# Program order, PSUM banks and first loads of an eight-core block of FFN, state-space mixer and FFN are changed

### What is the reference?

```python
x = x + 0.5 * ffn(layernorm(x))      # [16, 256, 256] float32
x = x + mamba(layernorm(x))          # W_in, conv of 4 taps, SiLU, scan over time, gate, RMS norm, W_out
x = x + 0.5 * ffn(layernorm(x))      # the same weights again

def ffn(x):                          # two experts, the better one by the gate's score
    e = argmax(softmax(x @ Wg.T))
    out0 = gelu(x @ W0a.T + b0a) @ W0b.T + b0b
    out1 = relu(x @ W1a.T + b1a) @ W1b.T + b1b
    return where(e == 0, out0, out1)

def step(h, inp):                    # the mixer's state, 8 heads of 64, 16 states
    h = h * exp(dt * A) + (dt * x_t) * B_t
    return h, h @ C_t                # dt = softplus(dt + dt_bias)
```

### What was edited?

Identity, the first quarter of the first-layer weights and the parameters are issued by ScalarE. The gate's weights come as one row, VectorE subtracts the two gate rows in it, a matmul with ones spreads the difference to all partitions, and ScalarE copies it out. The fourfold identity that the scans read is made by GpSimd from the single one. The warm-up has 31 matmuls ahead of the first transposes and 9 behind them (19 and 4 before). The call lists of all compute engines have the same other calls in another order, and all fills of the eight banks are dealt anew. The lists are cut here to their first parts and to the second sequence's softplus steps.

```diff
-K_TRI = K_ID + 4 * P
+K_TRI = K_ID + P
...
-        ident, ident4 = cst[:, K_ID:K_ID + P], cst[:, K_ID:K_ID + 4 * P]
+        ident = cst[:, K_ID:K_ID + P]
+        ident4 = sb("ident4", 4 * P)[:, :]
         bo, bias_row = sb("bo", NEXP * D), sb("bias_row", NEXP * D, F32R)
         ones_rows = sb("ones_rows", P, F32R)
-        wgr = sb("wgr", NEXP * D)
-        gprod = [wgr[:, D:2 * D], sb("gprod", D)[:, :]]
-        ones = sb("ones", 1)
+        wg_row, wgr = sb("gprod", NEXP * D), sb("wgr", D)
+        gprod = [wg_row[:, t * D:(t + 1) * D] for t in range(TPS)]
+        ones, ones_row = sb("ones", 1), sb("ones_row", P)
...
+            g.memset(ones_row[0:1, :], 1.0).then_inc(ones_set, 1)
...
+        def act_first_loads(a):
+
+            a.dma_start(cst[:, 0:P], consts[:, 0:P]).then_inc(s_id, 16)
+            a.dma_start(st_wa[:, 0:n_wa // NPAIR], wa[:, 0:n_wa // NPAIR]).then_inc(s_wa[0], 16)
+            a.dma_start(prm[:, :], params).then_inc(s_prm, 16)
...
-        def pool_gate(g):
-
-            g.wait_ge(s_wg, 16)
-            g.tensor_tensor(wgr[:, 0:D], wgr[:, 0:D], wgr[:, D:2 * D], ALU.subtract).then_inc(gate_set, 1)
+        def dve_gate_row(v):
+
+            v.wait_ge(s_wg, 16)
+            v.tensor_tensor(wg_row[0:1, 0:D], wg_row[0:1, 0:D], wg_row[0:1, D:2 * D], ALU.subtract).then_inc(gate_row_set, 1)
+
+        def pe_gate_rows(pe):
+
+            dst, done = fill(pe, "WG")
+            pe.wait_ge(ones_set, 4)
+            pe.wait_ge(gate_row_set, 1)
+            pe.matmul(dst[:, 0:D], ones_row[0:1, :], wg_row[0:1, 0:D], start=True, stop=True).then_inc(done, 1)
+
+        def act_gate_rows(a):
+            src, done = filled(a, "WG")
+            a.activation(wgr[:, :], src[:, 0:D], ACT.Copy).then_inc(done, 1)
+
+        def pool_ident4(g):
+
+            g.wait_ge(s_id, 16)
+            g.tensor_copy(ident4.rearrange("p (h n) -> p h n", h=4),
+                          ident.unsqueeze(1).broadcast_to([P, 4, P])).then_inc(ident4_set, 1)
...
         def dve_scan(v, s, c, half):
...
+            v.wait_ge(ident4_set, 1)
...
             for t in range(TPS):
                 sp.dma_start(X[:, t, :], xv[t]).then_inc(s_x[t], 16)
-            sp.dma_start(st_wa[:, 0:pair], wa[:, 0:pair]).then_inc(s_wa[0], 16)
-            sp.dma_start(cst[:, 0:P], consts[:, 0:P]).then_inc(s_id, 16)
+            sp.dma_start(wg_row[0:1, :], wg).then_inc(s_wg, 16)
             sp.dma_start(st_wa[:, pair:2 * pair], wa[:, pair:2 * pair]).then_inc(s_wa[1], 16)
-            sp.dma_start(prm[:, :], params).then_inc(s_prm, 16)
             for n in range(TPS, NTILE):
                 sp.dma_start(X[:, n, :], xv[n]).then_inc(s_x[n], 16)
             for p in range(2, NPAIR):
                 sp.dma_start(st_wa[:, p * pair:(p + 1) * pair], wa[:, p * pair:(p + 1) * pair]).then_inc(s_wa[p], 16)
-            sp.dma_start(wgr[:, :], wg).then_inc(s_wg, 16)
...
         def _(pe):
-            for n in range(19):
+            for n in range(0, 31):
                 pe_warm(pe, n)
             pe_turn(pe, 0)
-            for n in range(19, 23):
+            for n in range(31, 40):
                 pe_warm(pe, n)
+            pe_gate_rows(pe)
             pe_first(pe, 0, 0)
             pe_first(pe, 0, 1)
+            pe_first(pe, 0, 2)
+            pe_turn(pe, 1)
             pe_first(pe, 0, 3)
-            pe_turn(pe, 1)
-            pe_first(pe, 0, 2)
+            pe_first(pe, 1, 0)
+            pe_first(pe, 1, 1)
             pe_second(pe, 0, 1, 0)
-            pe_first(pe, 1, 0)
-            pe_second(pe, 0, 1, 1)
             pe_second(pe, 0, 0, 0)
             pe_second(pe, 0, 0, 1)
-            pe_first(pe, 1, 1)
-            pe_second(pe, 0, 1, 2)
+            pe_second(pe, 0, 1, 1)
             pe_second(pe, 0, 0, 2)
             pe_second(pe, 0, 0, 3)
+            pe_second(pe, 0, 1, 2)
             pe_second(pe, 0, 1, 3)
-            pe_first(pe, 1, 3)
             pe_second(pe, 1, 0, 0)
             pe_first(pe, 1, 2)
+            pe_first(pe, 1, 3)
             pe_turn(pe, 2)
             pe_second(pe, 1, 1, 0)
+            pe_second(pe, 1, 0, 1)
+            pe_bcdt(pe, 0)
             pe_second(pe, 1, 1, 1)
-            pe_bcdt(pe, 0)
-            pe_second(pe, 1, 0, 1)
             pe_dt(pe, 0)
...
         def _(a):
+            act_first_loads(a)
             act_warm(a)
...
+            act_gate_rows(a)
...
             dve_normed(v, 0)
+            dve_clip(v)
+            dve_gate_row(v)
             dve_wa_lo(v, 0)
-            dve_stats(v, 1, 0)
             dve_xt_lo(v, 0)
             dve_wa_lo(v, 1)
-            dve_wa_lo(v, 2)
+            dve_stats(v, 1, 0)
             dve_stats(v, 1, 1)
-            dve_wa_lo(v, 3)
             dve_moments(v, 1)
             dve_veps(v, 1)
-            dve_gate(v, 0)
-            dve_masks(v, 0)
+            dve_wa_lo(v, 2)
+            dve_wa_lo(v, 3)
             dve_normed(v, 1)
             wb_lo(v, 0)
+            dve_gate(v, 0)
+            dve_xt_lo(v, 1)
             hidden_lo(v, 0, 0)
+            wb_lo(v, 1)
+            dve_masks(v, 0)
             dve_bias_lo(v)
-            wb_lo(v, 1)
             hidden_lo(v, 0, 1)
-            dve_xt_lo(v, 1)
             hidden_lo(v, 0, 2)
-            dve_clip(v)
...
             dve_dt_step(v, 1, 2)
-            dve_state(v, 0)
             dve_dt_step(v, 1, 3)
+            dve_dt_step(v, 1, 4)
+            dve_dt_step(v, 1, 5)
+            dve_dt_step(v, 1, 6)
+            dve_dt_step(v, 1, 7)
+            dve_dt_step(v, 1, 8)
+            dve_dt_step(v, 1, 9)
+            dve_dt_step(v, 1, 10)
             dve_tap(v, 1, 1, 1)
-            dve_dt_step(v, 1, 4)
-            dve_skip(v, 0, 0)
-            dve_tap(v, 1, 0, 3)
-            dve_gated(v, 0, 0)
+            dve_skip(v, 0, 1)
...
             pool_start(g)
+            pool_ident4(g)
             pool_rstd(g, 0)
-            pool_gate(g)
             pool_rstd(g, 1)
             wb_lo(g, 2)
+            pool_wi_lo(g, 0)
             wb_lo(g, 3)
```

More of the change, by code:

```diff
@@ L246, in macaron @@
         wb_hi_done, wb_lo_done = sem("wb_hi_done"), [sem(f"wb_lo{e}_done") for e in range(NEXP)]
-        ones_set, gate_set, wo_scaled = (sem(n) for n in ("ones_set", "gate_set", "wo_scaled"))
+        ones_set, gate_row_set, ident4_set, wo_scaled = (sem(n) for n in (
+            "ones_set", "gate_row_set", "ident4_set", "wo_scaled"))
         bias_cleared, bias_hi_done, bias_set = (sem(n) for n in ("bias_cleared", "bias_hi_done", "bias_set"))
@@ L450, in dve_gate @@
             if j == 0:
-                v.wait_ge(gate_set, 1)
+                emptied(v, "WG")
             else:
@@ L861, in act_cpt @@
             if s == 0:
-                a.wait_ge(ones_set, 4)
+                a.wait_ge(ones_set, 5)
             for q in range(NQ):
@@ L1025, in _ @@
             pe_first(pe, 1, 2)
+            pe_first(pe, 1, 3)
             pe_turn(pe, 2)
             pe_second(pe, 1, 1, 0)
+            pe_second(pe, 1, 0, 1)
+            pe_bcdt(pe, 0)
             pe_second(pe, 1, 1, 1)
-            pe_bcdt(pe, 0)
-            pe_second(pe, 1, 0, 1)
             pe_dt(pe, 0)
-            pe_pair(pe, 0, "X", 0)
+            pe_pair(pe, 0, 'X', 0)
+            pe_second(pe, 1, 0, 2)
             pe_second(pe, 1, 1, 2)
-            pe_second(pe, 1, 0, 2)
+            pe_pair(pe, 0, 'X', 1)
@@ L1049, in _ @@
-            pe_dt(pe, 1)
-            pe_px(pe, 0, 1)
+            pe_sums(pe, 0)
+            pe_decay(pe, 0, 0, 0)
+            pe_decay(pe, 0, 0, 1)
+            pe_decay(pe, 0, 1, 0)
+            pe_bc(pe, 0)
+            pe_turn(pe, 3)
+            pe_pair(pe, 0, 'G', 0)
+            pe_bcdt(pe, 1)
+            pe_pair(pe, 0, 'G', 1)
+            pe_px(pe, 0, 1)
+            pe_px(pe, 0, 0)
+            pe_dt(pe, 1)
+            pe_decay(pe, 0, 1, 1)
             pe_cpt(pe, 0)
-            pe_px(pe, 0, 0)
@@ L1053, in _ @@
-            pe_pair(pe, 1, "X", 1)
+            pe_y(pe, 0, 0)
             pe_state(pe, 0)
-            pe_y(pe, 0, 0)
+            pe_pair(pe, 1, 'X', 0)
+            pe_pair(pe, 1, 'X', 1)
             pe_y(pe, 0, 1)
-            pe_pair(pe, 1, "G", 0)
-            pe_pair(pe, 1, "G", 1)
+            pe_out(pe, 0, 0)
             pe_bc(pe, 1)
+            pe_decay(pe, 1, 0, 1)
             pe_ms(pe, 0, 0)
-            pe_out(pe, 0, 0)
+            pe_decay(pe, 1, 1, 1)
+            pe_sums(pe, 1)
@@ L1062, in _ @@
             pe_ms(pe, 0, 1)
-            pe_sums(pe, 1)
-            pe_decay(pe, 1, 0, 1)
+            pe_decay(pe, 1, 1, 0)
             pe_out(pe, 0, 1)
+            pe_px(pe, 1, 0)
             pe_decay(pe, 1, 0, 0)
-            pe_px(pe, 1, 0)
+            pe_pair(pe, 1, 'G', 1)
+            pe_pair(pe, 1, 'G', 0)
             pe_cpt(pe, 1)
-            pe_decay(pe, 1, 1, 1)
             pe_px(pe, 1, 1)
+            pe_turn(pe, 4)
             pe_state(pe, 1)
-            pe_decay(pe, 1, 1, 0)
@@ L1073, in _ @@
-            pe_turn(pe, 4)
             pe_y(pe, 1, 0)
```

(208 more changed lines are left out.)

33 lines of the change are left out of this document (6 added, 27 removed), and 25 rows, old and new, of the table PSUM_FILLS.

### Where does the old version spend its time?

How to read it: one execution, slowest core, us unless ns; L and a number is a source line. 1 busy time by engine, 2 the same in 40 slices (tenths; PEclk the granted TensorE clock), 3 DMA queues, 4 the chain that set the end, 5 groups by cost and what they waited for, 6 DMA issues and landing times.

```text
span 115.0 us, 2198 instructions; the slowest of 8 cores (112.5 to 115.0 us)
## 1 busy us (share of the span) xinstructions
PE 97.6 (85%) x769; PEld 87.8 (76%) x769; DVE 88.3 (77%) x204; ACT 69.1 (60%) x132; POOL 48.1 (42%) x56
## 2 busy tenths in 40 slices
PE   6809988699698998999864995975999999999990
PEld 4407977699698997898741994854888999999990
DVE  0517899479984699999999999999994796266451
ACT  5007697396976696789579773882447870259500
POOL 5200334099130790665990496764408552000000
PEclk9995899999999999999999999999599999999999
DMA  3899998200000000000000000000000000002002
GB/s 92 84 247 296 322 328 278 119 9 0 0 3 3 6 0 0 0 0 6 0 0 0 0 0 0 9 0 0 3 0 6 0 0 0 0 6 85 6 0 91
DMA packets 2894, 5.74 MB, mean 50 GB/s; under 512 B 450, under 2 KB 1602, under 8 KB 2756
## 3 DMA queue, kind: packets, MB, share of 16 engines
q1 hardware_dynamic: 2884, 5.61, 17.4%
HBM read 5.08 MB, written 0.52 MB: 49 GB/s over the span
## 4 chain that ended last, share of the span: by engine, by line
DVE 34%; PE 31%; DMA 12%; issue 11%; SPq 6%; ACT 3%; POOL 1%; DVEq 0%
PE bank L265 25%; DMA stage_io<-in_win 12%; DVE acc L605 5%; DVE decay L781 4%; PE bank L881 2%; DVE dec L701 2%; DVE dtv L711 2%; DVE hid_lo L501 2%; DVE X L549 2%; DVE eA L673 2%; DVE st L367 2%; ACT acc L589 1%; DVE wgr L456 1%; DVE M L798 1%; DVE dtv L668 1%
## 5 line engine op out<-in xcount | busy, mean ns | idle before, releaser
L265 PE MATMUL bank<-xt_hi,wa_hi 128*128 128x256 f32 x64 | 18.1, 304 | 0.9 <-DVE part L542 0.9
L265 PE MATMUL bank<-wb_hi,hid_hi 128*128 128x256 f32 x64 | 18.2, 284 | 0.3 <-DVE wb_lo L309 0.3
L265 PE MATMUL bank<-wb_lo,hid_hi 128*128 128x256 f32 x64 | 17.9, 279 | 0.0
L488 ACT ACTIVATE hidf<-bank,prm 128x256 f32<-128x256 f32 x32 | 13.3, 469 | 7.5 <-PE bank L265 4.9
L265 PE MATMUL bank<-wb_hi,hid_lo 128*128 128x256 f32 x64 | 17.9, 279 | 0.0
L265 PE MATMUL bank<-xt_hi,wa_lo 128*128 128x256 f32 x64 | 17.2, 290 | 0.0
L265 PEld LDWEIGHTS bank<-xt_hi,wa_hi 128*128 128x128 f32 x64 | 12.9, 202 | 2.2 <-DVE part L542 1.1
L501 DVE TENSOR_TENSOR hid_lo<-hidf,hid_hi 128x512 fp32r<-128x512 f32 x14 | 11.4, 812 | 4.2 <-ACT hid_hi L495 4.2
L265 PE MATMUL bank<-xt_lo,wa_hi 128*128 128x256 f32 x64 | 13.3, 289 | 0.9 <-DVE xt_lo L437 0.9
L605 DVE SCALAR_TENSOR_TENSOR acc<-bank,prm,acc 128x255 f32<-128x255 f32 (+5 forms) x30 | 13.6, 466 | 0.0
L265 PEld LDWEIGHTS bank<-xt_hi,wa_lo 128*128 128x128 f32 x64 | 12.8, 200 | 0.0
(11 more groups left out here) (136 smaller groups left out, 255.8 us busy)
## 6 DMA issues: line engine op xcount, KB each, us to landing
stage_io<-in_win SPq DMA_DIRECT2D x1, 1152.0 KB, 13.8
stage_ab<-in_wa SPq DMA_DIRECT2D x4, 256.0 KB, 6.8
stage_ab<-in_wb SPq DMA_DIRECT2D x2, 512.0 KB, 9.1
X<-in_x SPq DMA_DIRECT2D x4, 128.0 KB, 4.3
stage_io<-in_wout SPq DMA_DIRECT2D x1, 512.0 KB, 14.6
out<-X SPq DMA_DIRECT2D x4, 128.0 KB, 1.7
cst<-in_cst SPq DMA_DIRECT2D x1, 384.5 KB, 14.1
wgr<-in_wg SPq DMA_DIRECT2D x1, 256.0 KB, 7.5
```

Of the source, the lines that this page charges most:

```text
L265: ins = pe.matmul(dst, lhs(a, k), rhs(b, k), start=begin and n == 0, stop=end and n == len(passes) - 1)
L488: ins = a.activation(hidf[n % 2][:, m, :], src[:, m * SEQ:(m + 1) * SEQ], func, bias=prm[:, Q_B0 + 2 * p + m:Q_B0 + 2 * p + m + 1])
```

### How long did it take before?

| | |
|---|---|
| time, median of 3 (lowest to highest) | 116.45 us (116.25 to 116.93) |
| the profiled execution's own time | 116.74 us |
| its span, slowest core (all cores) | 115.0 us (112.5 to 115.0) |
| TensorE busy | 97.6 us (85%) |
| VectorE busy | 88.3 us (77%) |
| ScalarE busy | 69.1 us (60%) |
| GpSimd busy | 48.1 us (42%) |
| HBM read | 5.08 MB |

### What happened to the run time?

Change in run time: -3.2%.

The changed kernel took 113.11 us (112.2 to 113.48, 4 runs) against 116.69 us: the ratio to the kernel before is 0.968 (95% interval 0.962 to 0.975). The prediction was 113.7 us.

What follows compares the result with a forecast made beforehand. The start waits for data, VectorE is full in the middle, TensorE limits the last third. 3 us gained, about 0.8 lost, 0.6 guessed: 2.8 us less, 113.7 us, range 111.2 to 116.7.

Steps and rivals of the forecast that it cites:

- The start is worth about 2 us: Start of the kernel: earlier transposes, full-speed first products and earlier projection weights, overlapping, together gain about 2 us.
- the first transposes 1.5 us earlier: Start: with identity, first weights and parameters on a second queue, transposes come about 1.5 us earlier, limited by the warm-up.
- the projection weights 0.8 us earlier: Start: gate rows drop from 256 KB to one row, taking 0.8 us off the queue ahead of the projection weights.
- The first products keep full speed: Start, TensorE: with no long pause the first products should not run at half speed, some 0.7 us more gained.
- The clip is worth 1 us: Parameter clip moved to when GpSimd is idle: up to 1.6 us off VectorE's path, counted as 1 us after overlap.
- Steps in a row wait for each other and cost 0.8 us: Second sequence's softplus: eight steps in a row, each waiting for the one before, about 0.1 us each, 0.8 us lost.
- 0.6 us from a denser TensorE order: Near 80 us: a denser order of TensorE's work gains 0.6 us, called a bare guess.
- The gate row's costs: Row subtraction on VectorE, extra matmul and eviction: about 0.5 us each, partly hidden, set against the gains.

### Why was the prediction right in the total and wrong in its parts?

The main cause: most of the gain of 3.2%, if not all, is that of the new call lists. With them and the old start the kernel took 0.975 (0.966 to 0.984) of the time before. The whole change took 0.968 (0.962 to 0.975) and, measured once more, 0.979 (0.965 to 0.993). With the new start and the old lists, the one execution that can be compared took 116.62 us, where the kernel before took 116.4 to 117.9 on that chip. In the new lists VectorE stands less behind GpSimd's long operations, and ScalarE loads fewer function tables: VectorE's thirty operations of 16 columns (the softplus steps among them) took 12.1 us before and 6.7 after, and ten table loads became six. That the first matters is shown by putting parts of the old order back, below, and less firmly for the table loads; the new order of TensorE's list and the new deal of the banks were not tried by themselves and may have a share.

What the gain consists of in VectorE's list is seen on core 1 of both kernels. Before, the first softplus step of the second sequence started beside a split of 1024 columns on GpSimd:

```profile
56.85 1.82 DVE L701 TENSOR_SCALAR dec<-dec 128x16 f32<-128x16 f32 x1
...
56.25 2.38 POOL L339 TENSOR_TENSOR wo_lo<-stage_io,wo_hi 128x1024 fp32r<-128x1024 f32 x1
```

It took 1.82 us and ended at 58.67, where GpSimd ended at 58.63. After, the split is done earlier, and the steps run while GpSimd is idle (its row shows the 3.40 us):

```profile
57.15 0.17 DVE L729 TENSOR_SCALAR dec<-dec 128x16 f32<-128x16 f32 x1 [0.48 <-ACT dec L714]
...
58.77 0.59 DVE L739 SCALAR_TENSOR_TENSOR dtv<-dtv 128x16 f32<-128x16 f32 x3
...
60.12 1.27 POOL L945 TENSOR_TENSOR y_lo<-yg,y_hi 128x512 fp32r<-128x512 f32 x1 [3.40 <-ACT y_hi L935]
```

By the Trainium skill, page "SBUF — State Buffer", section "Who interferes with whom", VectorE and GpSimd share a pair of ports under an exclusive lock, and the one that starts second waits until the first is done. By that rule the trace agrees: the short operation ends within 0.04 us of GpSimd's.

Point by point:

- **"The start is worth about 2 us" was wrong.** The prediction had the first transposes 1.5 us earlier and the projection weights 0.8 us earlier. On the mean of eight cores the transposes came 1.0 us later (8.55 against 7.55), the first product 1.6 us later (11.19 against 9.58), and the projection weights 0.07 us earlier. In all traces together, the first product came at 9.6 to 11.0 us with the old start and at 11.2 to 12.1 with the new one. The failed step is to read what each transfer waited for from the old queue and to forget that the transfers share their engines. Issued beside identity, weights and parameters, the second tile of X came late: the first statistics were done at 6.92 us against 4.68, and with the new start in the old lists at 7.39. Before, the X tiles went first, and on the slowest core the identity was last; on four others the transposes started at 6.6 to 6.7 us already. The prediction argued from the worst core of one run. Something of the start shows only at the end: with the old start in the new lists, VectorE's two normalizations ahead of the last FFN's transposes took 1.67 us beside GpSimd (1.46 in the kernel before), and 0.71 with the new one, and the end came 0.6 us later; that was not foreseen, and its cause is open.
- **"The first products keep full speed" held on most cores.** The mean granted clock of the first 20 us rose from 0.92 to 0.97, and six cores of eight had 1.00 in them, where two had it before. But the nine warm-ups and the gate matmul ahead of the first product used up what this gave. In the core that ended last, TensorE had stood idle for 2.24 us before the transposes at 9.49 us, and from 10 to 16 us it was granted 0.50, the lower level of 1.2 GHz.
- **"The clip is worth 1 us" had the mechanism, but not the size, and not by itself.** The clip is three operations of 8 columns on the parameters. Put back to its late place in the changed kernel it cost about 1.8 us (a ratio of 0.991 against 0.975 for the new lists with the old start on the same chip), because two of its operations stood behind GpSimd again (1.27 and 1.75 us) and TensorE, which then waited, was granted half its clock (0.50, for 3 us on the core looked at). Moved early in the old lists it gave nothing (1.000, 0.996 to 1.005), as the next operation then stood behind GpSimd.
- **"Steps in a row wait for each other and cost 0.8 us" had the wrong sign.** Each does start about 0.2 us behind the last, but set apart again they made the kernel 3.5% slower (1.014 against 0.979), about 4 us. The operations of 16 columns took 1.9 us of that; VectorE's waits for taps that ScalarE had not prepared, and a lower granted clock (mean 0.88 against 0.96 in that part of the mixer), are in the rest. The prediction priced the steps by their dependence and did not look at what GpSimd did meanwhile. It also counted eight steps, and ten stand in a row.
- **The table loads were not seen.** The old page shows ScalarE at 60% busy, and four loads fewer looked like idle time saved. Moving one call, so that two loads came back in the mixer, cost about 1.6% (0.995 against 0.979; the intervals touch). Each load took 1.28 us in every trace. The Trainium skill, page "ScalarE: Activation LUTs", section "Table sets: the hidden batching unit", says to group calls by table set. By that rule the trace agrees in the count, ten loads down to six; but grouping alone, in lists made for another order, made the kernel 3.4% slower (120.94 us), since TensorE waited 2.8 us for a call that the grouping had delayed.
- **"0.6 us from a denser TensorE order", a guess,** stands against 0.9 us from the last FFN's transposes to the end, of which the new lists with the old start kept 0.3. The other 0.6 goes with the two normalizations named above and not with TensorE's order. What makes the 0.3 was not tried.
- **The gate row's costs** (a subtraction, a matmul and an eviction, about 0.5 us each) were named and then left out of the sum. On the slowest core the matmul took 1.22 us, at the lower clock, ahead of the first product.
- **The total was near by luck of cancelling terms:** 2 us too many for the start and 0.8 charged wrongly, against gains that were missed or too small.

The costs of the three placements (about 1.8, 4 and 1.9 us) add up to more than twice the whole gain, and of what was tried alone in the old lists nothing helped. They are therefore not shares of the gain: each shows that the new lists lean on that placement. How much of the 3.6 us each brought can't be said.

### What carries over to other kernels?

Where VectorE is full, look for short operations with long records and lay GpSimd's timeline beside them: here work moved into GpSimd's idle time was worth more than its own duration, and a chain of tiny steps ran best in such a room. A list of calls is one design over all engines, so a single call moved alone may give nothing or cost, and a part of a good order can't be priced alone. A wait that stalls TensorE can cost more than itself, so read the granted clock of the stretch behind it. Before transfers are spread over a second queue, ask which one the first computation needs, and ask it over all cores and not on the slowest one only.

### What was not expected of the hardware?

- Three loads on a second queue (348 KB by their sizes) made the 128 KB tiles of X land later. On core 1 the median from issue to landing went from 4.4 to 5.9 us, while the identity's went from 4.6 to 2.6 (issues before, then after):

```profile
X<-in_x SPq DMA_DIRECT2D x4, 128.0 KB, 4.4
...
cst<-in_cst SPq DMA_DIRECT2D x1, 64.0 KB, 4.6
```

```profile
X<-in_x SPq DMA_DIRECT2D x4, 128.0 KB, 5.9
...
cst<-in_cst ACTq DMA_DIRECT2D x1, 64.0 KB, 2.6
```

  The Trainium skill, page "DMA: Bandwidth & Descriptors", section "Issuing engines are not separate DMA queues", says that transfers issued by different engines run on the same 16 DMA engines and interleave. By that the trace agrees.
- A wait behind GpSimd is counted as busy time of VectorE: 0.17 us of work can be recorded as 1.82. A busy share of 100% may thus hold waiting.
- The wait moves rather than vanishes. VectorE's fourteen splits of hidden values took 10.8 us before and 12.8 after on the mean of the cores, 2.0 more, beside the 5.4 us less of its 16-column operations. In the second trace of the changed kernel they took 11.6 us.
- TensorE's idle time was paid twice. With the clip put back it stood idle for 2.40 us on one core, and with the softplus steps apart for 1.82 us on another; the granted clock was 0.50 for the next 3 us in the first and 0.51 for the next 13 us in the second, which hold another wait of 1.42 us. The matmuls took 0.41 us in the record there and 0.28 otherwise.
